# One signal a step in place of one a half, in the first two layers of a mixture of experts on one core

### Which function is being tuned?

```python
def _L0_gnn_ref(x, edge_row, edge_col, W1, b1, W2, b2):
    agg = jax.ops.segment_sum(x[edge_col], edge_row, num_segments=N_NODES)
    h = agg + (1.0 + EPS) * x
    h = h @ W1 + b1
    out = h @ W2 + b2
    return out
...
def _L0_ffn_ref(x, Wr, br, W1, b1, g1, be1, m1, v1, W2, b2, g2, be2, m2, v2, Wo, bo):
...
    feat = jnp.mean(x, axis=0)
    w = jax.nn.softmax(feat @ Wr + br, axis=-1)
    h = jnp.einsum('bfd,edh->bfeh', x, W1) + b1
    h = jax.nn.relu(_bn(h, g1, be1, m1, v1))
    h = jnp.einsum('bfeh,ehk->bfek', h, W2) + b2
    h = jax.nn.relu(_bn(h, g2, be2, m2, v2))
    y = jnp.einsum('bfeh,ehd->bfed', h, Wo) + bo
    return jnp.einsum('bfed,fe->bfd', y, w)
x = x + _L0_gnn_ref(_layernorm(x, axis=-1), src, dst, L0_gnn_W1, L0_gnn_b1, L0_gnn_W2, L0_gnn_b2)
x = x + _L0_ffn_ref(_layernorm(x, axis=-1)[None], L0_ffn_Wr, ...)[0]
```

### Which lines change?

ScalarE computes both halves of a layer after one wait and signals once. VectorE subtracts both halves in one instruction and signals once. In VectorE's program `lo1(x + 1)` now stands behind the third place of pairs, and `lo2(x - 1)` behind the first place of step x; before, `lo2(x, 0)` and `lo2(x, 1)` stood in step x itself. TensorE signals and waits once a layer. The masks signal only for the first nine pairs, and later pairs wait for the additions behind which their masks were made. Some small signals of the router and of the rows are merged too.

```diff
-            def z1(x, h):
+            def z1(x):
...
-                act.wait_ge(s["l1_done"], 2 * x + h + 1)
+                act.wait_ge(s["l1_done"], x + 1)
...
+                for h in range(2):
+                    sc, sh = bns[:, 0, 2 * e + h:2 * e + h + 1], bnt[:, 0, 2 * e + h:2 * e + h + 1]
+                    nc.scalar.activation(h1[:, e % 2, 0, h, 0:w], PA[:, h, 0:w], ACT.Relu, bias=sh, scale=sc)
+                    ins = nc.scalar.activation(PA[:, h, 0:w], PA[:, h, 0:w], ACT.Relu, bias=sh, scale=sc)
+                ins.then_inc(s["z1_ready"], 1)
...
-            def z2(x, h):
+            def z2(x):
...
-            def lo2(x, h):
+            def lo2(x):
                 e, w = x % EX, GS[x // EX] * P
-                dve.wait_ge(s["z2_ready"], 2 * x + h + 1)
-                V.tensor_tensor(h2[:, e % 2, 1, h, 0:w], PB[:, h, 0:w], h2[:, e % 2, 0, h, 0:w],
+                dve.wait_ge(s["z2_ready"], x + 1)
+                V.tensor_tensor(h2[:, e % 2, 1, :, 0:w], PB[:, :, 0:w], h2[:, e % 2, 0, :, 0:w],
                                 ALU.subtract).then_inc(s["lo2_ready"], 1)
...
                 for p in plan[x][0]:
                     add_pair(p)
-                if x + 1 < EX * G:
-                    lo1(x + 1, 0)
+                if x:
+                    lo2(x - 1)
...
                 for p in plan[x][1]:
                     add_pair(p)
-                if x + 1 < EX * G:
-                    lo1(x + 1, 1)
...
                 for p in plan[x][2]:
                     add_pair(p)
-                lo2(x, 0)
+                if x + 1 < EX * G:
+                    lo1(x + 1)
...
-                lo2(x, 1)
...
+            lo2(EX * G - 1)
...
-                pe.wait_ge(s["oh_ready"], p + 1)
+                if p < RING:
+                    pe.wait_ge(s["oh_ready"], p + 1)
+                else:
+                    pe.wait_ge(s["acc_done"], 2 * max(p - RING, 4) + 2)
...
                 if half >= halves_of(x):
                     return
-                pe.wait_ge(s["z2_ready"], 2 * x + 2)
-                pe.wait_ge(s["lo2_ready"], 2 * x + 2)
+                pe.wait_ge(s["z2_ready"], x + 1)
+                pe.wait_ge(s["lo2_ready"], x + 1)
```

More of the change, by code:

```diff
@@ L579, in rows @@
                     act.wait_ge(s["yT_done"], halves_upto(g, -1))
-                for i in range(GS[g]):
-                    nc.scalar.activation(hs[:, i, :], accf[:, bass.ds(b[i] * D, D)], ACT.Copy).then_inc(s["hs_ready"], 1)
+                for half in range(nhalf(g)):
+                    for i in bins_of(g, half):
+                        ins = nc.scalar.activation(hs[:, i, :], accf[:, bass.ds(b[i] * D, D)], ACT.Copy)
+                    ins.then_inc(s["hs_ready"], 1)
             def rows_T(g, half):
@@ L596, in normalise @@
                 act.wait_ge(s["hT_done"], halves_upto(g + 1, -1))
-                for i in range(GS[g]):
-                    nc.scalar.activation(hs[:, i, :], xt[:, g % 2, i, :], ACT.Identity, bias=nmr[:, i:i + 1],
-                                         scale=rstd[:, i:i + 1]).then_inc(s["y_ready"], 1)
+                for half in range(nhalf(g)):
+                    for i in bins_of(g, half):
+                        ins = nc.scalar.activation(hs[:, i, :], xt[:, g % 2, i, :], ACT.Identity, bias=nmr[:, i:i + 1],
+                                                   scale=rstd[:, i:i + 1])
+                    ins.then_inc(s["y_ready"], 1)
             def y_high(g, half):
@@ L609, in exps @@
                 for i in range(GS[g]):
-                    nc.scalar.activation(ew[:, i, :], lg[:, i, :], ACT.Exp, bias=nmx[:, i:i + 1],
-                                         accum_out=es[:, i:i + 1]).then_inc(s["ex_ready"], 1)
+                    ins = nc.scalar.activation(ew[:, i, :], lg[:, i, :], ACT.Exp, bias=nmx[:, i:i + 1],
+                                               accum_out=es[:, i:i + 1])
+                ins.then_inc(s["ex_ready"], 1)
             def weights_T(g):
@@ L615, in weights_T @@
                 nc.scalar.activation(wT[:, 0:GS[g] * P], PQ[0:3 * EX, 0:GS[g] * P], ACT.Copy).then_inc(s["wT_sb"], 1)
-            def z1(x, h):
+            def z1(x):
                 e, w = x % EX, GS[x // EX] * P
-                act.wait_ge(s["l1_done"], 2 * x + h + 1)
+                act.wait_ge(s["l1_done"], x + 1)
                 if x >= 2:
[L622 to L626, removed]
-            def z2(x, h):
+                    act.wait_ge(s["l2_done"], x - 1)
+                for h in range(2):
[4 more added lines that the diff above has]
+            def z2(x):
                 e, w = x % EX, GS[x // EX] * P
-                act.wait_ge(s["l2_done"], 2 * x + h + 1)
+                act.wait_ge(s["l2_done"], x + 1)
                 if x >= 2:
                     act.wait_ge(s["l3_done"], all_thirds(x - 2))
[L634 to L637, removed]
+                for h in range(2):
+                    sc, sh = bns[:, 1, 2 * e + h:2 * e + h + 1], bnt[:, 1, 2 * e + h:2 * e + h + 1]
+                    nc.scalar.activation(h2[:, e % 2, 0, h, 0:w], PB[:, h, 0:w], ACT.Relu, bias=sh, scale=sc)
+                    ins = nc.scalar.activation(PB[:, h, 0:w], PB[:, h, 0:w], ACT.Relu, bias=sh, scale=sc)
+                ins.then_inc(s["z2_ready"], 1)
             act.wait_ge(s["ord_ready"], 1)
@@ L649, in _ @@
             exps(0)
-            for h in range(2):
-                z1(0, h)
+            z1(0)
             for x in range(EX * G):
@@ L660, in _ @@
                     y_high(g + 1, 0)
-                if x + 1 < EX * G:
-                    z1(x + 1, 0)
                 if after and e == 5:
@@ L665, in _ @@
                 if x + 1 < EX * G:
-                    z1(x + 1, 1)
+                    z1(x + 1)
                 if e == 1:
                     weights_T(g)
-                z2(x, 0)
                 if after and e == 3:
@@ L675, in _ @@
                     normalise(g + 1)
-                z2(x, 1)
+                z2(x)
                 if after and e == 7:
@@ L907, in onehots @@
                     ins = V.tensor_scalar(onehot[:, k % SLOTS, :], iota_row[:], srel[:, k:k + 1], None, ALU.is_equal)
-                ins.then_inc(s["oh_ready"], 1)
+                return ins
             pati = pat.bitcast(I32)
@@ L935, in _ @@
                     for p in range(2 * blk - 6, min(2 * blk - 4, RING)):
-                        onehots(p)
+                        onehots(p).then_inc(s["oh_ready"], 1)
             dve.wait_ge(s["sched_pe"], 6 + NBLK)
@@ L982, in own @@
             def own(ins, wait=True):
-                ins.then_inc(s["own"], 1)
-                count[0] = count[0] + 1
                 if wait:
+                    ins.then_inc(s["own"], 1)
+                    count[0] = count[0] + 1
                     dve.wait_ge(s["own"], count[0])
@@ L1033, in router @@
                 T = GS[g]
-                dve.wait_ge(s["ex_ready"], FIRST[g + 1])
+                dve.wait_ge(s["ex_ready"], g + 1)
                 own(V.reciprocal(er[:, 0:T], es[:, 0:T]))
@@ L1046, in router_parts @@
                 own_at[g] = count[0]
-                V.tensor_tensor(w3[:, 0:T, EX:2 * EX], wn[:, 0:T, :], wh[:, 0:T, :], ALU.subtract).then_inc(s["w_ready"], 1)
+                V.tensor_tensor(w3[:, 0:T, EX:2 * EX], wn[:, 0:T, :], wh[:, 0:T, :], ALU.subtract)
                 for i in (0, 2):
-                    V.tensor_copy(w3[:, 0:T, i * EX:(i + 1) * EX], wh[:, 0:T, :]).then_inc(s["w_ready"], 1)
+                    ins = V.tensor_copy(w3[:, 0:T, i * EX:(i + 1) * EX], wh[:, 0:T, :])
+                ins.then_inc(s["w_ready"], 1)
             def biases(g, half):
@@ L1056, in biases, with lo1 @@
                 V.tensor_tensor(to, to, PQ[:, 0:n * D], ALU.add).then_inc(s["bo_added"], 1)
-            def lo1(x, h):
+            def lo1(x):
                 e, w = x % EX, GS[x // EX] * P
-                dve.wait_ge(s["z1_ready"], 2 * x + h + 1)
-                V.tensor_tensor(h1[:, e % 2, 1, h, 0:w], PA[:, h, 0:w], h1[:, e % 2, 0, h, 0:w],
+                dve.wait_ge(s["z1_ready"], x + 1)
+                V.tensor_tensor(h1[:, e % 2, 1, :, 0:w], PA[:, :, 0:w], h1[:, e % 2, 0, :, 0:w],
                                 ALU.subtract).then_inc(s["lo1_ready"], 1)
-            def lo2(x, h):
+            def lo2(x):
                 e, w = x % EX, GS[x // EX] * P
-                dve.wait_ge(s["z2_ready"], 2 * x + h + 1)
-                V.tensor_tensor(h2[:, e % 2, 1, h, 0:w], PB[:, h, 0:w], h2[:, e % 2, 0, h, 0:w],
+                dve.wait_ge(s["z2_ready"], x + 1)
+                V.tensor_tensor(h2[:, e % 2, 1, :, 0:w], PB[:, :, 0:w], h2[:, e % 2, 0, :, 0:w],
                                 ALU.subtract).then_inc(s["lo2_ready"], 1)
@@ L1112, in _ @@
             maxima(0)
-            for h in range(2):
-                lo1(0, h)
+            lo1(0)
             for x in range(EX * G):
@@ L1300, in rows_T @@
             def rows_T(g, half):
```

(20 more changed lines are left out.)

### What does the profiler show before the change?

How to read it: one execution, slowest core, us unless ns; L and a number is a source line. 1 busy time by engine, 2 the same in 40 slices (tenths; PEclk the granted TensorE clock), 3 DMA queues, 4 the chain that set the end, 5 groups by cost and what they waited for, 6 DMA issues and landing times.

```text
span 1479.5 us, 26272 instructions
## 1 busy us (share of the span) xinstructions
PE 1204.5 (81%) x8259; PEld 821.7 (56%) x8259; DVE 1214.2 (82%) x3444; ACT 910.1 (62%) x1735; POOL 868.8 (59%) x928
## 2 busy tenths in 40 slices
PE   0036345646788988999999999999999999999996
PEld 0035334425566655656666666666666666666665
DVE  7999899876778887878988888888888889887664
ACT  6984981034557555655657566665765666576777
POOL 1241390177777777777777777777777777652000
PEclk9987666757999999999999999999999999999999
DMA  8521130053344344343433434343343434322000
GB/s 239 190 57 29 43 129 4 22 164 108 109 117 123 106 118 119 108 129 107 134 106 106 135 107 134 106 134 106 107 134 104 133 104 120 103 84 67 1 19 16
DMA packets 82574, 150.89 MB, mean 102 GB/s; under 512 B 17191, under 2 KB 55370, under 8 KB 82436
## 3 DMA queue, kind: packets, MB, share of 16 engines
q0 software_dynamic: 39840, 108.84, 25.8%
q1 hardware_dynamic: 42596, 40.36, 8.8%
HBM read 129.87 MB, written 19.27 MB: 101 GB/s over the span
## 4 chain that ended last, share of the span: by engine, by line
PE 58%; DVE 20%; POOL 7%; ACT 5%; issue 5%; DMA 4%; DVEq 1%; ACTq 0%; SPq 0%
PE PA L1368 13%; PE PB L1384 13%; POOL gbuf L481 7%; DVE zz L727 5%; DVE zz L728 5%; PE PL L1402 5%; PE PN L1402 5%; PE PT L1402 4%; PE PT L1317 3%; DMA gbuf<-xn_hilo,dsti 3%; DVE acc L977 2%; ACT junk L552 2%; PE PT L1296 2%; PE PN L1296 2%; PE PL L1296 2%
## 5 line engine op out<-in xcount | busy, mean ns | idle before, releaser
L481 POOL DMA_INDIRECT gbuf<-xn_hilo,dsti x830 | 788.4, 950 | 337.3 <-issue 228.5
L1368 PE MATMUL PA<-yT,wsplit 128*128 128x512 f16 (+3 forms) x1440 | 292.9, 343 | 2.5 <-DVE h L1061 2.5
L1384 PE MATMUL PB<-h,wsplit 128*128 128x512 f16 (+3 forms) x1440 | 293.5, 342 | 0.0
L635 ACT ACTIVATE h<-PB,bnt,bns 128x512 f16<-128x512 f32 (+3 forms) x240 | 167.9, 700 | 197.0 <-PE PB L1384 196.3
L624 ACT ACTIVATE h<-PA,bnt,bns 128x512 f16<-128x512 f32 (+3 forms) x240 | 167.1, 696 | 159.1 <-PE PA L1368 158.9
L1061 DVE TENSOR_TENSOR h<-PA,h 128x512 f16<-128x512 f32 (+3 forms) x240 | 140.4, 587 | 60.7 <-ACT PA L625 60.1
L1368 PEld LDWEIGHTS PA<-yT,wsplit 128*128 128x128 f16 x1440 | 133.8, 99 | 93.2 <-DVE h L1061 2.8
L1067 DVE TENSOR_TENSOR h<-PB,h 128x512 f16<-128x512 f32 (+3 forms) x240 | 140.2, 587 | 55.1 <-ACT PB L636 54.6
L1384 PEld LDWEIGHTS PB<-h,wsplit 128*128 128x128 f16 x1440 | 135.4, 99 | 89.0 <-issue 1.9
L907 DVE TENSOR_SCALAR onehot<-iota_row,srel 128x128 f16<-128x128 f16 x830 | 182.4, 274 | 0.0
L636 ACT ACTIVATE PB<-PB,bnt,bns 128x512 f32<-128x512 f32 (+3 forms) x240 | 160.1, 667 | 0.0
(11 more groups left out here) (233 smaller groups left out, 2024.5 us busy)
## 6 DMA issues: line engine op xcount, KB each, us to landing
gbuf<-xn_hilo,dsti POOLq DMA_INDIRECT x830, 2.8
xn_hilo<-onehot SPq DMA_DIRECT2D x49, 128.0 KB, 1.7
xt<-x_whole_bins SPq DMA_DIRECT2D x49, 128.0 KB
out<-xt SPq DMA_DIRECT2D x49, 128.0 KB
acc<-in_x SPq DMA_DIRECT2D x4, 1536.0 KB
x_whole_bins<-acc SPq DMA_DIRECT2D x4, 1536.0 KB, 12.2
h<-in_L_ffn_W SPq DMA_DIRECT2D x16, 256.0 KB, 2.8
h<-in_L_ffn_Wo SPq DMA_DIRECT2D x8, 256.0 KB, 3.7
```

The lines of the kernel that those rows point to most:

```text
L481: pool.indirect_dma_start(gbuf[:, k % SLOTS, :], None, xn_dram, bass.IndirectOffsetOnAxis(dsti[:, k:k + 1], 0)).then_inc(gat[k % SLOTS], 16)
L635: nc.scalar.activation(h2[:, e % 2, 0, h, 0:w], PB[:, h, 0:w], ACT.Relu, bias=sh, scale=sc)
L1368: last = T_.matmul(PA[:, h, 0:w], wsp[0][:, e, k, wp, h * P:(h + 1) * P], yT[:, g % 2, yp, k, 0:w], start=n == 0, stop=n == 5)
L1384: last = T_.matmul(PB[:, h, 0:w], wsp[1][:, e, k, wp, h * P:(h + 1) * P], h1[:, e % 2, yp, k, 0:w], start=n == 0, stop=n == 5)
```

### How fast was the old version?

| | |
|---|---|
| time, median of 3 runs | 1479.41 us (1478.42 to 1479.43) |
| the profiled execution's own time | 1481.35 us |
| its span | 1479.5 us |
| PE busy | 1204.5 us (81%), 8259 instructions |
| DVE busy | 1214.2 us (82%), 3444 instructions |
| ACT busy | 910.1 us (62%), 1735 instructions |
| POOL busy | 868.8 us (59%), 928 instructions |
| chain that ended last | PE 58%, DVE 20%, POOL 7%, ACT 5%, issue 5%, DMA 4% |
| L1061, `lo1`, 240 instructions | 140.4 us busy, mean 587 ns |
| L1067, `lo2`, 240 instructions | 140.2 us busy, mean 587 ns |

### What did the forecast say?

The prediction took TensorE as the bound where the change acts. Stalls of 76 us, less 15 to 20 us absorbed by idle time, plus about 5 us in narrower steps, gave about +62 us: 1541 us, range 1508 to 1570.

### What happened to the run time?

Change in run time: +5.2%.

The changed kernel takes 1555.17 us (median of 8 runs, 1551.85 to 1560.69) against 1478.78 us before (8 runs, 1477.38 to 1479.74). The ratio is 1.0523, with a 95% interval of 1.0507 to 1.0539: it is 5.2% slower. The profiled execution has a span of 1552.6 us, 73.1 us more than before.

A forecast was written before the change was run, and what follows sets the result against it.

The forecast's parts named there:

- TensorE sets the pace and VectorE's order matters more than its load: Where the change acts, TensorE is busy 99.1 of 100 us; VectorE, at 86, is not the limit but works in order.
- One subtraction of 1024 columns takes 1.2 us: VectorE's low-half subtraction: one merged instruction at 1.2 us replaces two of 512 columns, saving about 0.15 us per layer.
- A stall of 1.05 us a step, 76 us over the 72 steps of four bins: Four-bin steps: TensorE's third layer waits for the subtraction behind the pair's additions, mean 1.05 us, 76 us in all.
- the fifth step of eight: The step of e = 4 in four-bin groups: the linear matmuls were expected to hide the stall.
- The third step (e = 2): The step shown: third layer could start only at about 911.95 in place of 910.93, a stall of 1.0 us.
- Existing idle time absorbs 15 to 20 us: TensorE's existing idle time, 0.9 us per 100 us and 10 us in the earlier stretch, takes 15 to 20 us off.
- The narrower steps add about 5 us: Steps narrower than four bins: halves no longer overlap between ScalarE and TensorE, about 5 us added.
- The rival, that the stalls vanish because VectorE reaches the additions earlier, 1470 us: VectorE, relieved of instructions and signals, reaches the additions earlier; only TensorE's small waits are won; about 1470 us; chance of faster 0.08.

### Why was the prediction right in its direction and cause, and what its terms missed?

The measured outcome is 5.2% slower, 76.4 us, for 62 us forecast. Its main cause is the new place of one VectorE instruction. The subtraction that gives the second layer's low halves of step x-1 stands behind the additions of the first pair of graph entries in step x, and the third layer of step x-1, which needs it, comes early in step x. TensorE's idle time ahead of the third layer rose from 14.3 to 116.0 us over the kernel, and in the step read it ended 0.09 us after that subtraction. With that subtraction moved ahead of the pair and all else of the change kept, the kernel took 1486.8 us against 1477.87 us on the same chip. With only that subtraction moved behind the pair in the kernel before, it took 1534.5 us.

- **TensorE sets the pace and VectorE's order matters more than its load.** This held. VectorE was 86.4 us of 100 busy before and 80.0 us after, and the kernel became slower: TensorE went from 99.1 to 93.0 us of 100. The Trainium skill, page "TensorE: Matmul & The Clock Gate", section "Architectural detail: the array is 16× 32×32, not 1× 128×128", says that ScalarE's and VectorE's queues are strictly first in, first out, and that TensorE's can pull weight loads ahead of matmuls in flight. The trace agrees for VectorE: in one step it sat idle 1.01 us for the pair, until 902.84, while the subtraction's input had been ready since 901.42.
- **One subtraction of 1024 columns takes 1.2 us.** It took 1.22 us. The Trainium skill, page "VectorE: DVE Perf Modes", section "The TRN2 errata — SBUF-src ops pay a fixed extra latency per instruction", gives (N + 151) / 0.96 ns for an f32 `tensor_tensor`, an estimate of 1.22 us for N = 1024; the trace agrees, although one operand lies in PSUM and the other is f16.
- **A stall of 1.05 us a step, 76 us over the 72 steps of four bins.** This term was about 14 us too large. In those groups the changed kernel has 61 such stalls and 61.9 us, 0.86 us a step. The single stall was well sized, 1.01 us on average. But in the two groups read (830 to 925 us and 1017 to 1112 us) the fifth step of eight, with the next group's linear matmuls ahead of the third layer, has none. The prediction saw this and still took nearly a whole stall for the mean of all eight. The third step (e = 2), for which it read 1.0 us, lost 0.72 us in the first of these groups and 1.01 us in the second.
- **Existing idle time absorbs 15 to 20 us.** This missed too, and the other way. In the nine groups of four bins TensorE had only 9.2 us of idle time before. The 10 us that the prediction read between 520 and 600 us belong to groups of three bins, in which it counted no stalls. Measured, 61.9 us of stalls made the nine groups 57.6 us longer, so 4.3 us were absorbed. The two errors cancel: the two terms give 56 to 61 us together, and that the measured 57.6 us lies among them is luck.
- **The narrower steps add about 5 us.** This is the term that made the sum too small: they added 6.3 us in the first four groups and 5.4 + 3.8 us in the last two, 15.5 us together. The reason given, that halves no longer overlap between ScalarE and TensorE, is borne out for the last group: merged, but with the subtraction ahead of the pair, a step of it took 3.56 us in place of 3.09. There TensorE has little work to hide a longer hand-over (14.5 of 25.1 us busy before). For the first four groups the reason is not borne out: the same kernel reached the store of the fourth group at 634.81 us, against 634.98 before. What the prediction left out there is the stall itself. The third layer waits 37.6 us in these groups in the changed kernel, most of it absorbed where TensorE had waited for gathered rows (34.1 us before, 8.0 after).
- **The rival, that the stalls vanish because VectorE reaches the additions earlier, 1470 us.** They did not vanish. Only what was to be won beside them shows: with the subtraction ahead of the pair, eight four-bin groups took 690.67 us in place of 696.38, and the last three groups of that kernel lose more than these 5.7 us.

Two points stay open. The late subtraction alone costs 56.6 us and the rest of the change alone 8.9 us; together they cost 76.4 us, 10.9 us more than the sum. By the spans the excess is 11.3 us: it is 7.55 us before the store of the fourth group and 8.87 us in the next eight groups, and behind them the changed kernel loses 5.12 us less than the two alone do together. Why the two add to each other is not shown. Before the fourth store the changed kernel's first layer waits 7.9 us for VectorE's first-layer subtraction, but with the second layer's subtraction ahead of the pair it waits 6.1 us there and no time is lost, so this wait by itself is not the cause. And the masks' and the router's fewer signals, and the later place of the first layer's subtraction, were not tried by themselves. The traces give no sign of a gain from the masks': a pair's two additions, with two masks between them, start 0.66 us apart before (909.60 and 910.26) and 0.67 us apart after (902.84 and 903.51). The Trainium skill, page "VectorE: DVE Perf Modes", section "The DRAIN you can't avoid", says that a signal after each of eight VectorE operations costs no more than one after the last; these intervals agree.

### What carries over to other kernels?

When signals or halves of a pipeline are merged, the order of the merged piece in its engine's program is a change of its own. Ask for each piece what the engine must wait for ahead of it, and who waits for it behind. Here the piece was ready 2.4 us earlier, but stood behind a wait for something else. Less busy time on the engine that feeds the bottleneck (122.6 us for that subtraction in place of 140.2) bought nothing here. The merging itself was paid for at the narrow end, where hand-overs between engines set the step, and not in the narrow groups at the start, so compare the kernels stage by stage. And where a forecast adds a cost and takes off slack, both have to be read in the same stage.

### What was not expected of the hardware?

In the profiled execution of the kernel with merged halves and the subtraction first, the slowest of its four runs, the granted clock of TensorE fell near the end. Stretches of 6 us (columns as above):

```profile
1437.00:1443.00 6.00, 5.16 (x50) 3.76 (x48) 3.36 (x6) 4.08 (x8) 0.00 (x0) 1.00 0.01 1
1443.00:1449.00 6.00, 4.21 (x22) 2.54 (x23) 2.55 (x7) 2.10 (x6) 0.00 (x0) 0.76 0.01 3
...
1479.00:1485.00 6.00, 3.25 (x24) 2.23 (x24) 1.45 (x4) 1.48 (x4) 0.00 (x0) 0.60 0.00 0
```

The mean clock was 0.76 of full speed between 1443 and 1449, so for part of it TensorE ran at the lower of its two levels, 1.2 GHz. In the 6 us before, it had been 5.16 us busy at the full clock. Between 1479 and 1485 us the mean was 0.60, and the last third layer, from 1483.10 on, took 1.44 us where the same six matmuls took 0.81 us at the full clock (1472.10). In the changed kernel, with the same merged halves, the clock was 1.00 in the whole three-bin group and 0.99 in the last one, and these took 54.77 and 28.90 us and not 56.47 and 29.80. So of the 7.1 + 4.7 us that these groups lost in the kernel with the subtraction first, some 2.6 us may belong to the clock of that one execution and not to the merging.
